# Normalising the text rows of an attention step on GpSimd instead of VectorE

**Profiler page.** How to read it: one execution, slowest core, us unless ns; L and a number is a source line. 1 busy time by engine, 2 the same in 40 slices (tenths; PEclk the granted TensorE clock), 3 DMA queues, 4 the chain that set the end, 5 groups by cost and what they waited for, 6 DMA issues and landing times.

```text
span 1390.6 us, 29512 instructions
## 1 busy us (share of the span) xinstructions
PE 1309.6 (94%) x10056; PEld 1264.3 (91%) x10056; DVE 956.3 (69%) x1975; ACT 837.9 (60%) x1859; POOL 553.3 (40%) x470
## 2 busy tenths in 40 slices
PE   7999978489999999999989999799999999999997
PEld 5788866389999999999988999799999999999996
DVE  4788888566555568678776633267877777778774
ACT  5677755243344444444535565478888888888884
POOL 2223325717653324535533067403333333333334
PEclk9999999689999999999988999899999999999999
DMA  7244244856664565656563245557777777777774
GB/s 231 96 153 161 79 156 164 297 172 186 182 168 133 135 190 151 192 168 161 151 199 128 69 149 176 178 176 232 227 225 226 234 239 239 234 231 232 231 228 88
DMA packets 140670, 252.61 MB, mean 182 GB/s; under 512 B 19024, under 2 KB 118592, under 8 KB 126272
## 3 DMA queue, kind: packets, MB, share of 16 engines
q1 hardware_dynamic: 88352, 181.81, 37.8%
q0 software_dynamic: 32608, 49.70, 17.1%
q10 hardware_dynamic: 19648, 20.34, 4.3%
HBM read 165.70 MB, written 73.52 MB: 172 GB/s over the span
## 4 chain that ended last, share of the span: by engine, by line
PE 78%; POOL 7%; DVE 5%; issue 4%; DMA 3%; ACT 2%; SPq 0%; POOLq 0%; DVEq 0%; ACTq 0%
PE bank L675 62%; POOL xs L1614 6%; PE bank L613 4%; PE bank L594 4%; PE bank L667 3%; PE bank L717 1%; PE bank L577 1%; DMA text<-xs 1%; PE bank L602 1%; PE bank L522 1%; PE bank L537 1%; ACT area L872 1%; PE bank L649 1%; DMA AR<-acc 0%; PE bank L529 0%
## 5 line engine op out<-in xcount | busy, mean ns | idle before, releaser
L675 PE MATMUL bank<-x_h,w_h 128*128 128x256 f32 x1392 | 403.5, 290 | 0.6 <-DVE h_l L1411 0.6
L675 PE MATMUL bank<-x_h,w_l 128*128 128x256 f32 x1392 | 395.7, 284 | 0.0
L675 PE MATMUL bank<-x_l,w_h 128*128 128x256 f32 x1392 | 395.7, 284 | 0.0
L675 PE MATMUL bank<-w_h,h_h 128*128 128x256 f32 x1392 | 394.6, 283 | 0.0
L675 PE MATMUL bank<-w_h,h_l 128*128 128x256 f32 x1392 | 394.0, 283 | 0.0
L675 PE MATMUL bank<-w_l,h_h 128*128 128x256 f32 x1392 | 393.9, 283 | 0.0
L1321 DVE TENSOR_TENSOR w_l<-raw,w_h 128x1024 fp32r<-128x1024 f32 x224 | 267.6, 1251 | 13.8 <-ACT w_h L917 13.8
L675 PEld LDWEIGHTS bank<-x_h,w_h 128*128 128x128 f32 x1392 | 269.3, 193 | 0.8 <-issue 0.8
L675 PEld LDWEIGHTS bank<-x_l,w_h 128*128 128x128 f32 x1392 | 269.3, 193 | 0.0
L675 PEld LDWEIGHTS bank<-x_h,w_l 128*128 128x128 f32 x1392 | 268.7, 193 | 0.0
L675 PEld LDWEIGHTS bank<-w_l,h_h 128*128 128x128 f32 x1392 | 267.2, 192 | 0.0
(11 more groups left out here) (219 smaller groups left out, 1758.9 us busy)
## 6 DMA issues: line engine op xcount, KB each, us to landing
raw<-in_W1b SPq DMA_DIRECT2D x39, 1024.0 KB
raw<-in_W2b SPq DMA_DIRECT2D x39, 1024.0 KB, 5.4
text<-xs SPq DMA_DIRECT2D x71, 256.0 KB, 5.1
xs<-fill ACTq DMA_DIRECT2D x26, 680.0 KB, 4.6
raw<-in_W1a SPq DMA_DIRECT2D x16, 1024.0 KB
raw<-in_W2a SPq DMA_DIRECT2D x16, 1024.0 KB, 4.9
b2b<-in_b SPq DMA_DIRECT2D x39, 128.0 KB, 4.7
X<-in_x SPq DMA_DIRECT2D x4, 1024.0 KB, 13.2
```

Source lines behind the costliest of these rows:

```text
L675: last = mm(dst, lhs(c, p), rhs(c, q), start=(c == 0 and n == 0), stop=(c == chunks - 1 and n == 2))
```

**Timings so far.**

| what | before |
|---|---|
| time, median of 3 runs (lowest to highest) | 1393.34 us (1392.05 to 1393.79) |
| the profiled execution: time, span | 1392.16 us, 1390.6 us |
| mean granted TensorE clock | 0.968 of full speed |
| busy: TensorE, VectorE, ScalarE, GpSimd | 1309.6, 956.3, 837.9, 553.3 us |
| stretch 98 to 109 us (attention, steady): TensorE, VectorE, ScalarE, GpSimd busy | 11.00, 9.05, 8.37, 3.78 us |
| stretch 178 to 190 us (routing of the first half): the same | 6.95, 11.14, 5.84, 2.50 us |
| first and last `text` written by VectorE | 19.1 and 208.3 us |

**Task.**

```python
def _layernorm(x, eps=1e-05):
    m = mean(x); v = var(x)
    return (x - m) / sqrt(v + eps)

def _xattn_ref(text, img, mask, ...):          # text = _layernorm(x): 4 x 1024 rows of 256
    q = (_ln(text, ln_gamma) @ Wq)             # 8 heads of 64
    k, v = split(img @ Wkv)                    # 77 context rows and one null row
    attn = softmax(where(mask, (q*sc) @ (k*sc), -big))
    attended = _ln((attn @ v) @ Wo, out_gamma)
    activated = tanh(attended) + text
    return tanh(_moe(activated, ...) + activated)

x = x + _xattn_ref(_layernorm(x), ...)
x = x + _ffn_ref(_layernorm(x), ...)           # eight routed experts and a shared one
```

**Change tried.** The normalisation of the text rows (two `tensor_scalar` operations of 128x256, subtract the mean and multiply by the inverse deviation) leaves VectorE's step, where it stood after the two inversions of the sums, and stands at the head of GpSimd's step. Two one-element memsets of VectorE signal that the row statistics are there. GpSimd's steps begin at -1 and are written out in full, where eight of them were a loop.

```diff
+        text_stats = sem("text_stats")
@@ vector @@
             text_rsqrt(first_batch)
+            ve.memset(m1c[:, 0, 0:1], 0.0).then_inc(text_stats, 1)
@@ vector, att_step @@
-                if L:
-                    if known(s, 1):
-                        v.wait_ge(textT_ps, s)
-                        v.wait_ge(text_kept[1 - par], 16 * ((s - 1) // 2 + 1))
-                    for u in range(2):
-                        last = normed(2 * s + 2 + u, text[1 - par][:, u, :], row(X, 2 * s + 2 + u))
-                    last.then_inc(text_ready, 1)
@@ gpsimd, att_step @@
+                if below(s, NP_ - 1):
+                    if known(s, 1):
+                        pool.wait_ge(textT_ps, s)
+                        pool.wait_ge(text_kept[1 - par], 16 * ((s - 1) // 2 + 1))
+                    if isinstance(s, int) and s in (-1, 3):
+                        pool.wait_ge(text_stats, 1 if s < 0 else 2)
+                    for u in range(2):
+                        t = 2 * s + 2 + u
+                        last = po.tensor_scalar(text[1 - par][:, u, :], X[:, ds(t, 1), :].rearrange("p o d -> p (o d)"),
+                                                ln[:, 0, ds(t, 1)], ln[:, 1, ds(t, 1)], ALU.subtract, ALU.mult)
+                    last.then_inc(text_ready, 1)
                 for u in range(2):
                     if M:
@@ gpsimd @@
-            run_steps(pool, att_step, 0, 6, 14, 15)
+            run_steps(pool, att_step, -1, 15, 15, 15)
```

More of the change, by code:

```diff
@@ L1202, in att_step @@
             def att_step(s, par):
-                A, L = known(s, 0) and below(s, NP_), below(s, NP_ - 1)
+                A = known(s, 0) and below(s, NP_)
                 M = known(s, 1) and below(s, NP_ + 1)
```

**Estimate beforehand.** TensorE was taken to bound the steady steps, VectorE only the lead-in and from step 12. Terms -0.4 + 0.7 + 0.7 = +1.0 us gave 1394.3 us, range 1391.3 to 1399.

**After the run.** The edit hardly moved the run time (+0.25%).

The changed kernel took 1396.24 us (median of 8 runs, 1395.37 to 1398.44) against 1392.28 us for the kernel before (8 runs, 1391.29 to 1394.15): a ratio of 1.0025, with a 95% interval of 1.0015 to 1.0034. So it is slower by about 0.25%: some 3.5 us by the ratio, 3.96 us between the medians.

The account below looks back on a forecast made before the run.

Parts of the forecast that it names:

- the three places that the sum was made of: Step 12, -0.4 us; the score scale ahead of step 4, +0.7 us; the routing of step 12, +0.7 us.
- TensorE bounds the steady steps: In the steady steps TensorE is busy 11.00 of 11.00 us, so VectorE's shorter step buys nothing there.
- the 1.6 us: VectorE's saving per step from losing the text rows (1.60 us), mostly waiting beside GpSimd's multiplication of probabilities (1.29 us).
- the expected 0.4 us: Step 12, where the text is on the chain that ends last: about 0.4 us back.
- the size of the pair on GpSimd: Text pair following act_a on GpSimd: estimated 1.05 us, ending about 124.8 as z begins, leaving z 0.65 us slack.
- The forecast's way to a slower end: Pair takes 2.2 us on GpSimd, z some 0.5 us late in about eleven steps, both holds grown: about 1401 us.
- The two other losses expected: Text pair behind act_a holds VectorE's chains in step 12's routing and the score scale ahead of step 4, about 0.7 us each.

**Why the prediction was right in its range and wrong in its sum.**

The forecast was 1394.3 us within 1391.3 to 1399 us, a loss of 1.0 us, with a chance of 0.70 for a change within 0.2% and of 0.21 for a slower kernel. The measured time was 1396.24 us against 1392.28, slower by 0.25% with an interval of 0.15% to 0.34%, and by 0.18% (0.09% to 0.27%) when run again on another occasion. The range held; the sum was too small by some 1.5 to 3 us. That the direction held is partly luck: the three places that the sum was made of came to about +0.4 us in the profile, and most of the loss arose at places that it gave no term.

The main cause of the measured outcome is the very first pair of text rows, which is normalised in the lead-in, ahead of step 0. On VectorE it takes 0.74 us and lies ready at 19.85 us, 1.4 us before TensorE can use it. On GpSimd it takes 2.44 us; TensorE starts its transposes 0.5 us later than before (1.2 us in the profile where the input was late too), and the first eight score products behind that longer wait run mostly at a granted clock of 0.50 and take 3.8 to 4.1 us instead of 2.37. Together this is 1.9 to 2.9 us in the profiles. Moving this one pair alone made the kernel slower by 0.19% (0.08% to 0.29%); doing that pair twice, by 0.50%, with TensorE's start later by the length of the second pair; and with this pair back on VectorE and the other fifteen on GpSimd, 0.09% (0.00% to 0.18%) was left.

A second part goes with the fifteen later pairs and arises mostly around the routing. Between the lead-in's end and the first load of the experts' rows the two profiles of the change lose another 2.15 and 2.05 us, the kernel with the first pair back on VectorE 1.44 us, and the kernel with the first pair alone on GpSimd 0.17 us.

Point by point:

- That TensorE bounds the steady steps and that VectorE's time there buys nothing was right: two steps took 22.77 us before and after.
- That little of the 1.6 us is work, because the text rows ran beside a multiplication of GpSimd which holds VectorE anyway, was right. With the rows gone the next operations of VectorE take that wait: 1.08 us where such an operation takes 0.17 us. In step 12 the expected 0.4 us came back, 0.42 by the shift of the chain.
- The step that failed is the size of the pair on GpSimd, and with it the lead-in, which the sum left out. The pair was estimated at 1.05 us from a two-input multiplication of GpSimd (1.29 us for 624 elements); it took 2.43 us. The prediction named the lead-in as a place where VectorE sets the pace, but gave it no term and no reason for that. In the trace before TensorE waited there for ScalarE, and the rows had 1.4 us of slack: a pair of 1.05 us would have fitted into it, one of 2.43 us did not. Nor had the sum a term for TensorE's clock behind a longer wait, which at 1.4 to 1.7 us is the larger part of the lead-in's loss.
- The forecast's way to a slower end, 2.2 us for the pair and every step's `z` late, had nearly the right size for the pair and the wrong place. `z` kept 0.67 us of slack, because beside this operation of GpSimd it took its usual 0.88 us, where a small operation of VectorE beside the multiplication took 1.08 us in place of 0.17. Only with each later pair done twice did the steps grow, to 23.31 us for two.
- The two other losses expected, 0.7 us ahead of step 4 and 0.7 us in the routing between steps 12 and 13, were 0.3 and 0.54 us. Of the first, 0.22 us are four small operations beside the text pair (0.20 to 0.26 us in place of 0.18). Of the second, 0.40 us is an operation held by the residual addition of GpSimd (1.35 us against 0.95), not by the text pair: VectorE came to it earlier by what step 12 had saved, and it ended, as before, about 0.15 us behind the addition, so that the saving was lost again. Another 0.16 us is an operation beside the text pair (0.45 us against 0.29).

The Trainium skill, in "GPSIMD Engine Reference", section 4.1 (Engine selection), says that one-input elementwise work on GpSimd is roughly at line rate. The trace disagrees for this operation: 1.22 us a row tile on GpSimd and 0.37 us on VectorE.

What stays open is the largest piece of the second part. Behind the routing TensorE ran at the lower clock for longer than before (granted 0.50 in 194 to 196 us, 1.00 before), and one stretch of its work grew by 1.1 to 1.4 us: between the two attends of step 13 in both profiles of the change (9.21 and 9.11 us against 7.98), and between step 14's first attend and its second score mask with the first pair back on VectorE (8.06 us against 6.68). It is in neither of the two profiles that have the first pair alone on GpSimd, done once or twice. So it goes with the later pairs in the profiles at hand, but whether they cause it by the few tenths that they shift, or by anything else (GpSimd's steps were also written out in full there), was not tested. The 0.09% that is left beside the lead-in is too small for the times to split it.

**What to carry to other kernels.**

Work that moves to an idle engine must be priced on that engine by the same operation, not by a neighbour's; and at each place where it is used, the pipeline's fill first, because there is no step ahead in which a longer operation can hide. A saving in a span that ran beside another engine's hold is worth only what that hold, or the next one, does not take back. Where TensorE is made to wait a little longer, look at its clock behind the wait, for that can cost more than the wait.

**What the runs showed of the hardware.**

- `tensor_scalar` of 128x256 f32 with two per-partition operands took 1.22 us on GpSimd (32 of them, 1.21 to 1.37 us), 3.3 times its 0.37 us on VectorE, and about as long as GpSimd's two-input multiplication of 128x624 (1.24 us).
- It scarcely held VectorE: most two-input operations beside it took their usual time (0.16 us for the smallest), a few took longer, at worst 0.34 to 0.45 us in place of 0.17 to 0.29. Beside GpSimd's own two-input operations, operations of VectorE of 0.17 and 0.29 us took 1.08 and 1.35 us and ended 0.02 and 0.15 us behind them. The Trainium skill, "SBUF — State Buffer", section "SBUF: two separate sides", describes a port pair that the one engine keeps for its whole instruction while the other blocks. The trace agrees for GpSimd's two-input operations and not for this one.
- Where TensorE waited 0.99 us ahead of the first transposes, its granted clock stayed at 1.00; where it waited 1.57, 1.96 and 2.33 us, the clock was 0.50 (1.2 of 2.4 GHz) for most of the eight products behind the wait, and they took 3.80, 4.06 and 3.98 us in place of 2.37. With extra products in the wait it stayed at 1.00.
